# Graph layer: x also given transposed, ids and weights given as laid out, sums zeroed on POOL, two banks for the first layers of the prologue

## The chip, the cores and the metric

One core of a Trainium2 chip runs the kernel. The metric is the device time of one execution in microseconds, lower is better. Three runs of the kernel before gave 926.86, 929.87 and 931.82 us; the median is 929.87.

## What is computed

A graph of 6250 nodes with 128 features each and 100000 edges sorted by destination. In float32:

```python
hs, hd = h[src], h[dst]
e = jnp.concatenate([hs, hd], axis=1)
a1 = jnp.exp(jax.nn.relu(e @ W_att_1 + b_att_1))
...
att1 = jax.ops.segment_sum(a1, dst, num_segments=N)
...
avg_a = (a1 / att1[dst] + a2 / att2[dst] + a3 / att3[dst]) / 3.0
m = avg_a * relu(relu(relu(hs @ W_msg_1 + b_msg_1) @ W_msg_2 + b_msg_2) @ W_msg_3 + b_msg_3)
h_neigh = jax.ops.segment_sum(m, dst, num_segments=N) / jnp.maximum(deg, 1.0)
out = relu(concatenate([h, h_neigh], axis=1) @ W_c1 + b_c1) @ W_c2 + b_c2
x = layernorm(x + out)
```

The message of an edge depends on its source node alone, so it is worked out once for each node.

## The kernel before, in words

The kernel has two stages with a barrier of all engines between them (L587).

**The prologue** (L303 to L585) works out, for each node, a row of 131 numbers: the message and the three source halves of the attention logits. The rows go to a table in HBM, `message_table`. The 6250 nodes are taken in 13 chunks of 512 (four blocks of 128; the last chunk has 106 nodes). For each chunk SP loads x (L332). PE transposes it block by block (L536) into one bank, ACT copies that to `x_t` (L396), and SP stores `x_t` to a second table, `x_columns` (L347), which the final stage reads. PE does the first layer (L546), ACT adds the bias and takes the relu (L404), PE does the second layer (L557), DVE does bias and relu (`h2`, L470), and PE does the third layer with the logits, block by block (L581, L583). DVE copies the logits (L483, L484), adds the bias of the third layer (L487), and splits the destination halves of the logits into three bf16 parts with five chained small operations (`split_parts`, L276 and L278). ACT takes the relu of the rows (L409), SP stores them (L342), PE transposes the parts (L286), and ACT copies them to `split` (L414). The order on each engine is written out by hand: in its step s, PE transposes chunk s, does the first layer of chunk s-1, the second of s-2, the parts of s-5 and the third layer of s-3. The first and second layer have one bank each, so the next chunk's layer waits until the bank has been read.

Beside that, the prologue loads some thirty small pieces of ids, weights and biases with DMAs of their own (L313 to L371, L385). It turns the source ids into columns with transposes on PE and casts on DVE (L442, L446, L523), casts the destination ids (L498), makes constants on POOL (an identity, two ramps) that DVE casts (L448 to L452), and zeroes what the edge pass adds into: `acc` in pieces on ACT (L390) and DVE (L457), `sums_all` in pieces on DVE (L460), `counts` on POOL (L511). The pieces on DVE stand between the chained operations of `split_parts`.

**The edge pass** (from L940) takes the edges in units of two groups of 256. For each unit POOL gathers four times 128 rows from the message table with an indirect DMA (L948), into a ring of 12 units. PE spreads distances and logits, ACT and DVE make masks and weights, PE adds up messages by destination (L1028, L1032), and DVE adds the sums to `acc` and `sums_all` (L1335, L1338). POOL waits for the sums of the unit that had its ring slot. The first 76 groups (the "hot" ones) are counted instead of gathered and added by dense matmuls over all nodes. The final layers follow for the nodes that are complete. The program names the edge pass's own x columns `x_cols`; they come from `x_columns`.

Of the kernel before, what the change touches and what calls it, by code (L numbers as in the profile page):

```python
# [25 lines left out]

# [4 lines left out]
P = 128  # L31
HEADS = 3
WIN = 48
# [25 lines left out]
def gnn_program(nc, x, src, dst, w_msg, b_msg, w_att, b_att, w_c1, b_c1, w_c2, b_c2, table, hot_table, x_table, out):  # L59
# [4 lines left out]
    n_edges = src.shape[0]  # L64
# [36 lines left out]
    with ctx:  # L101
# [18 lines left out]
        w1 = sb("w1", [P, P])  # L120
        w2 = sb("w2", [P, P])
        w3 = sb("w3", [P, P])
        wc1 = sb("wc1", [P, 2, P])
        wc2 = sb("wc2", [P, P])
        w_logit = sb("w_logit", [P, 2 * HEADS])
        b1 = sb("b1", [P, 1])
        b2 = sb("b2", [P, 1])
        bc1 = sb("bc1", [P, 1])
        b3_all = sb("b3_all", [P, P])
        bc2_all = sb("bc2_all", [P, P])  # L130
        b_logit = sb("b_logit", [P, HEADS])
# [12 lines left out]
        zero_col = sb("zero_col", [P, 1])  # L144
# [13 lines left out]
        n_ids = 2 * n_rows * GROUP  # L158
# [20 lines left out]
        ids_i = fin[:, 0:n_ids].bitcast(i32).rearrange("p (j r e) -> p j r e", j=2, e=GROUP)  # L179
# [35 lines left out]
        src_f, _ = area(at, n_rows, GROUP)  # L215
        rows, at = area(at, 2, CHUNK, ROW)
        assert n_rows * GROUP <= 2 * CHUNK * ROW
        X_RING, T_RING = 4, 5


        acc_flat = acc[:, :, :].rearrange("p k n -> p (k n)")
        zeros = HEADS * n_pad
        act_share = zeros // (3 * n_chunks)
        dve_from = act_share * n_chunks
        dve_pieces = 4
        dve_share = -(-(zeros - dve_from) // (n_chunks * dve_pieces))
        sums_share = -(-n_pad // n_chunks)
        x_in, at = area(at, X_RING, CHUNK, P)
        x_t, at = area(at, T_RING, COLS)
# [3 lines left out]
        T_BANK, L1_BANK, L2_BANK, L3_BANK, LOGIT_BANK, PARTS_BANK = 0, 2, 3, 4, 6, 7  # L233
        IDS_BANKS = (1, PARTS_BANK)
        assert n_hot <= P < n_groups
        src_parts = (slice(0, 1), slice(1, n_rows))
        n_id_dmas = (full_groups // P + (full_groups % P > 0) + (tail_edges > 0))

        s_wb = [sem(f"s_wb{j}") for j in range(3)]
        s_wl = sem("s_wl")  # L240
        s_wu = sem("s_wu")
        s_x = [sem(f"s_x{c}") for c in range(n_chunks)]
        s_src0 = sem("s_src0")
        s_ids = [sem("s_src_in"), sem("s_dst_in")]
        s_idz = sem("s_idz")
        s_const = sem("s_const")
        s_cdve = sem("s_cdve")
        s_tr = sem("s_tr")
        s_xt = sem("s_xt")
        s_xs = [sem(f"s_xs{j}") for j in range(T_RING)]  # L250
# [12 lines left out]
        s_srcf = sem("s_srcf")  # L263
        s_srct = sem("s_srct")
        s_src = sem("s_src")
# [4 lines left out]
        def split_parts(dve, chain, blocks, fill=lambda step: None):  # L270


            value = per_node[:, blocks, 0:HEADS]
            for j in range(3):
                part = parts[:, blocks, j * HEADS:(j + 1) * HEADS]
                chain(dve.tensor_copy(part, value), lambda: fill(2 * j))  # L276
                if j < 2:
                    chain(dve.tensor_tensor(part_rest[:, blocks, :], value, part, ALU.subtract),  # L278
                          lambda: fill(2 * j + 1))
                    value = part_rest[:, blocks, :]  # L280
# [8 lines left out]
        def chained(eng, s):  # L289

            count = [0]

            def chain(instruction, between=lambda: None):
                count[0] += 1
                instruction.then_inc(s, 1)
                between()
                eng.wait_ge(s, count[0])
            return chain
# [4 lines left out]
        with nc.Block() as block:  # L303
            @block.sync
            def _(sp):
                def load_ids(j, ids, rows_of_ids, landed):

                    for r in rows_of_ids:
                        if r == n_rows - 1:
                            sp.wait_ge(s_idz, 2)  # L310
                        n = min(P, full_groups - r * P)
                        if n > 0:
                            sp.dma_start(ids_i[0:n, j, r, :],  # L313
                                         ids[r * P * GROUP:(r * P + n) * GROUP].rearrange("(p e) -> p e", e=GROUP)
                                         ).then_inc(landed, 16)
                        if tail_edges and r == full_groups // P:
                            p = full_groups % P
                            sp.dma_start(ids_i[p:p + 1, j, r, 0:tail_edges],
                                         ids[full_groups * GROUP:n_edges].rearrange("(p e) -> p e", p=1)
                                         ).then_inc(landed, 16)  # L320

                def load_x(c):
                    n = nodes_of(c)
                    if c >= X_RING:
                        sp.wait_ge(s_tr, c - X_RING + 1)
                    if n == COLS:
                        to = x_in[:, c % X_RING, :, :]
                        of = x[c * COLS:(c + 1) * COLS, :].rearrange("(i p) f -> p i f", p=P)
                    else:
                        assert n <= P  # L330
                        to, of = x_in[0:n, c % X_RING, 0, :], x[c * COLS:n_nodes, :]
                    sp.dma_start(to, of).then_inc(s_x[c], 16)  # L332
# [11 lines left out]
                def store_x(c):  # L344
                    n = nodes_of(c)
                    sp.wait_ge(s_xt, c + 1)
                    sp.dma_start(x_table[:, c * COLS:c * COLS + n], x_t[:, c % T_RING, 0:n]).then_inc(s_xs[c % T_RING],  # L347
                                                                                                      16)

                load_ids(0, src, range(1), s_src0)  # L350
                AHEAD = 7
                for c in range(n_chunks + AHEAD):
                    if c < n_chunks:
                        load_x(c)
                    if c == 1:
                        load_ids(0, src, range(1, n_rows), s_ids[0])
                    if c == 2:
                        sp.dma_start(w3[:, :], w_msg[2]).then_inc(s_wb[2], 16)
                        sp.dma_start(b3_all[:, :], b_msg[2].partition_broadcast(P)).then_inc(s_wb[2], 16)
                    if c == X_RING - 1:  # L360
                        for k in range(HEADS):
                            for h in range(2):
                                sp.dma_start(w_logit[:, h * HEADS + k:h * HEADS + k + 1],
                                             w_att[k][h * P:(h + 1) * P, :]).then_inc(s_wl, 16)
                            sp.dma_start(b_logit[:, k:k + 1], b_att[k].partition_broadcast(P)).then_inc(s_wl, 16)
                    if c == X_RING:
                        load_ids(1, dst, range(n_rows), s_ids[1])
                        for to, of in ((bc1[:, :], column(b_c1)), (bc2_all[:, :], b_c2.partition_broadcast(P)),
                                       (wc1[:, :, :], w_c1.rearrange("(h p) f -> p h f", p=P)),
                                       (wc2[:, :], w_c2)):  # L370
                            sp.dma_start(to, of).then_inc(s_wu, 16)  # L371
                    if 0 <= c - X_RING < n_chunks:
                        store_x(c - X_RING)
                    if c >= AHEAD:
                        store_rows(c - AHEAD)
                for j in range(2):
                    sp.wait_ge(s_tab[j], 16 * len(range(j, n_chunks, 2)))
                for j in range(T_RING):
                    sp.wait_ge(s_xs[j], 16 * len(range(j, n_chunks, T_RING)))

            @block.scalar
            def _(act):
                for to, of, s in ((w1, w_msg[0], s_wb[0]), (b1, column(b_msg[0]), s_wb[0]),
                                  (w2, w_msg[1], s_wb[1]), (b2, column(b_msg[1]), s_wb[1])):
                    act.dma_start(to[:, :], of).then_inc(s, 16)  # L385
                act.wait_ge(s_const, 2)
                for c in range(n_chunks + 5):
                    if c < n_chunks:
                        a = c * act_share
                        act.copy(acc_flat[:, a:a + act_share], zero_col[:, 0:1].to_broadcast([P, act_share]))  # L390
                        n = nodes_of(c)
                        act.wait_ge(s_tr, c + 1)
                        if c >= T_RING:
                            act.wait_ge(s_l3, c - T_RING + 1)
                            act.wait_ge(s_xs[c % T_RING], 16 * (c // T_RING))
# [1048 lines left out]
```

## Time and profile before

| what | value |
|---|---|
| median of three runs | 929.87 us |
| the profiled execution, its own time | 927.37 us |
| its span in the trace | 925.5 us |
| PE busy | 809.6 us (87%) |
| DVE busy | 685.0 us (74%) |
| POOL busy | 635.8 us (69%) |
| ACT busy | 436.6 us (47%) |
| mean granted clock of TensorE | 0.801 |

The profiled execution lasted 1.9 us longer than its span, which is the work of the trace alone. Engines: PE is TensorE (PEld its weight loads), DVE VectorE, ACT ScalarE, POOL GpSimd, SP SyncE. Busy shares are means over both stages and do not say which engine sets the end. PEclk is the clock that TensorE was granted, as a share of 2.4 GHz. A timeline row gives start, duration, engine, line, operation, what is written and read, and in brackets how long the engine stood idle before it and what ended that.

### The profile page before, as it was taken

To read this page: it belongs to the slowest core of one execution; us is meant where nothing else is said; L and a number is where in the kernel's file an instruction comes from. 1 tells how busy PE (TensorE), PEld (TensorE's weight loads), DVE (VectorE), ACT (ScalarE), POOL (GpSimd) and SP (SyncE) were. 2 spreads that over 40 slices of the span, in tenths; PEclk is the share of its full clock that TensorE was granted. 3 is DMA by queue.
4 is the path that set the end of the run, shared out by engine and by line. 5 is a ranking of instruction groups with operands and counts; after the bars stand their busy time and mean duration, and the time that the engine had idled before them with its cause. 6 is when DMAs were issued, how large, how long until landed. Compare 5 with 4: busy or idle time off the path is not lost.

```text
span 925.5 us, 17729 instructions
## 1 busy us (share of the span) xinstructions
PE 809.6 (87%) x5356; PEld 526.8 (57%) x5356; DVE 685.0 (74%) x2398; ACT 436.6 (47%) x943; POOL 635.8 (69%) x640
## 2 busy tenths in 40 slices
PE   7976889898989989999999999988888898887873
PEld 5753555555555545555555555766666565565652
DVE  5777888888888896556665666788887777886674
ACT  5643323222223656777777674444444444444221
POOL 2007777777777777777777777777777777777730
PEclk9995555555555699999999999888898887997677
DMA  7535222222222222222222223233333322323210
GB/s 211 170 98 64 60 53 54 53 55 53 51 56 54 59 62 65 65 69 65 65 65 63 64 62 101 71 94 85 95 90 90 85 72 67 86 53 82 52 51 17
DMA packets 61597, 67.79 MB, mean 73 GB/s; under 512 B 15032, under 2 KB 48344, under 8 KB 61496
## 3 DMA queue, kind: packets, MB, share of 16 engines
q0 software_dynamic: 20160, 42.30, 19.1%
q1 hardware_dynamic: 40760, 24.15, 8.9%
q8 instruction: 46, 0.75, 0.3%
q14 instruction: 55, 0.45, 0.2%
q10 hardware_dynamic: 576, 0.13, 0.1%
HBM read 56.85 MB, written 9.68 MB: 72 GB/s over the span
## 4 chain that ended last, share of the span: by engine, by line
POOL 39%; DVE 23%; issue 17%; PE 10%; DVEq 2%; DMA 1%; ACT 0%; POOLq 0%
POOL work L948 39%; DVE counts L1222 5%; DVE fin L1211 4%; PE bank L1028 4%; DVE work L1229 2%; DVE fin L1204 2%; DVE shared L1338 2%; DVE work L1320 2%; DVE work L1294 1%; PE bank L1062 1%; DMA work<-message_table,src_t 1%; PE bank L1066 1%; PE bank L1032 1%; DVE acc L1335 1%; PE bank L762 1%
## 5 line engine op out<-in xcount | busy, mean ns | idle before, releaser
L948 POOL DMA_INDIRECT work<-message_table,src_t x630 | 629.2, 999 | 243.9 <-issue 187.1
L1028 PE MATMUL bank<-work 128*128 128x144 f32 (+8 forms) x1260 | 280.4, 358 | 75.7 <-DVE work L1320 75.4
L1028 PEld LDWEIGHTS bank<-work 128*128 128x128 f32 x1260 | 216.7, 242 | 97.8 <-DVE work L1320 82.9
L1134 ACT ACTIVATE work<-work 128x12 f32<-128x12 f32 x158 | 33.4, 211 | 281.7 <-DVE work L1307 264.8
L1335 DVE TENSOR_TENSOR acc<-acc,bank 128x144 f32 (+8 forms) x315 | 82.8, 263 | 48.8 <-issue 18.4
L1126 ACT ACTIVATE work<-work,one_col 48x512 bf16<-48x512 bf16 x158 | 113.8, 720 | 5.1
L1123 ACT ACTIVATE work<-bank,less_col 48x512 bf16<-48x512 f32 x158 | 107.4, 680 | 0.0
L1320 DVE TENSOR_TENSOR work<-work 128x576 f32<-128x576 f32 (+8 forms) x158 | 93.3, 590 | 16.8 <-DVE work L1315 0.5
L1032 PE MATMUL bank<-work 128*4 128x48 f32 (+8 forms) x1260 | 101.7, 209 | 0.0
L1120 ACT CAST work<-bank 48x18 bf16<-48x18 f32 x158 | 25.5, 162 | 130.6 <-PE bank L1002 126.6
L1062 PE MATMUL bank<-fin,work 128*128 128x384 f32 (+1 forms) x196 | 78.8, 526 | 3.8 <-DVE fin L1237 3.8
L1303 DVE TENSOR_REDUCE work<-bank 128x12 f32<-128x36 f32 x158 | 29.9, 189 | 68.1 <-PE bank L1013 66.9
L998 PE MATMUL bank<-dist_near,ident_bf 128*48 128x256 bf16 x315 | 77.2, 335 | 2.4 <-ACT work L1123 1.7
L1032 PEld LDWEIGHTS bank<-work 128*4 128x4 f32 x1260 | 53.4, 89 | 41.3 <-issue 10.2
L1066 PE MATMUL bank<-fin,pick 128*4 128x256 f32 (+1 forms) x294 | 71.9, 381 | 0.0
L1338 DVE TENSOR_TENSOR shared<-shared,bank 4x48 f32 (+8 forms) x315 | 59.5, 189 | 5.4 <-issue 1.2
L1107 ACT ACTIVATE fin<-hot_ld,work 128x256 f32<-128x256 f32 (+1 forms) x147 | 63.2, 492 | 0.0
L1013 PEld LDWEIGHTS bank<-work 48*128 48x128 bf16 x630 | 26.6, 97 | 52.1 <-issue 47.4
L1046 PE MATMUL bank<-fin 128*128 128x294 bf16 (+2 forms) x152 | 56.0, 524 | 0.0
L1066 PEld LDWEIGHTS bank<-fin,pick 128*4 128x4 f32 (+1 forms) x294 | 21.6, 86 | 53.2 <-issue 28.2
L1294 DVE TENSOR_TENSOR work<-columns,dst_t 128x192 f32<-128x192 f32 (+8 forms) x158 | 48.0, 305 | 5.0
L1222 DVE TENSOR_TENSOR counts<-counts,bank 128x294 f32 (+2 forms) x76 | 45.0, 592 | 8.8 <-DVE counts L1222 7.6
(129 smaller groups left out, 969.9 us busy)
## 6 DMA issues: line engine op xcount, KB each, us to landing
work<-message_table,src_t POOLq DMA_INDIRECT x630, 2.5
message_table<-work SPq DMA_DIRECT2D x12, 262.0 KB, 3.8
work<-message_table SPq DMA_DIRECT2D x48, 65.5 KB
work<-in_x SPq DMA_DIRECT2D x12, 256.0 KB, 4.0
x_columns<-work SPq DMA_DIRECT2D x12, 256.0 KB, 4.2
fin<-in_x SPq DMA_DIRECT2D x11, 256.0 KB, 2.8
x_cols<-x_columns SPq DMA_DIRECT2D x11, 256.0 KB, 3.3
out<-fin SPq DMA_DIRECT2D x11, 256.0 KB, 2.3
```

Of the source, the lines that this page charges most:

```text
L948: pool.indirect_dma_start(out=gath[:, n % RING, j * TILES + h, :], out_offset=None, in_=table[:, :], in_offset=bass.IndirectOffsetOnAxis(a ...
L998: pe.matmul(bank[DIST_BANK][0:WIN, j * GROUP:(j + 1) * GROUP], ident_bf[:, p:p + 1].to_broadcast([P, WIN]), dist_near[:, r, :], start=True ...
L1028: pe.matmul(sums[:, at:at + HEADS * w], rows_here[:, t, 0:P], wt_of(i)[:, t, :], start=h == 0, stop=h == TILES - 1)
L1032: last = pe.matmul(sums[SUMS_AT:SUMS_AT + HEADS + 1, at + HEADS * w:at + HEADS * w + w], a_col[:, i % TWO, t, :], mask_of(i)[:, t, :], sta ...
L1062: pe.matmul(bank[hot_banks[h]][:, 0:HEADS * P], rows_here[:, 0:P], hot_wt[0:m, b % TWO, :, h * P:(h + 1) * P], start=b == 0, stop=end)
L1066: last = pe.matmul(sums, pick[0:m, k * (HEADS + 1):(k + 1) * (HEADS + 1)], hot_wt[0:m, b % TWO, k, :], start=b == 0 and k == 0, stop=False)
L1123: act.activation(gap[0:WIN, 0:n * GROUP], bank[DIST_BANK][0:WIN, 0:n * GROUP], ACT.Abs, bias=less_col[0:WIN, 0:1]).then_inc(s_gap, 1)
L1126: act.activation(hot[0:WIN, i % TWO, 0:n * GROUP], gap[0:WIN, 0:n * GROUP], ACT.Relu, bias=one_col[0:WIN, 0:1], scale=-1.0).then_inc(s_hot, 1)
L1222: dve.tensor_tensor(here, here, bank[SIDE_BANKS[g % 2]][:, 0:w * n_blocks].rearrange("p (b d) -> p b d", d=w), ALU.add).then_inc(s_cadd, 1)
L1320: dve.tensor_tensor(wt_of(i).rearrange("p t (k w) -> p t k w", w=w), mask_of(i).unsqueeze(2).to_broadcast([P, n, HEADS, w]), a_col[:, i % ...
L1335: dve.tensor_tensor(here, here, of[:, at:at + HEADS * w].rearrange("p (k w) -> p k w", w=w), ALU.add)
L1338: dve.tensor_tensor(here, here, of[SUMS_AT:SUMS_AT + HEADS + 1, at + HEADS * w:at + HEADS * w + w], ALU.add).then_inc(s_acc, 1)
```

## The change

- x comes in a second time, transposed (`x_t`, 128 x 6250). The prologue loads its chunks from there into a ring of five, so the transposes of x, their bank, the copies L396 and the stores L347 go. The final stage reads `x_t` in place of `x_columns`.
- The ids come in as the kernel uses them: the source ids transposed and padded (one DMA straight into `src_t`), the destination ids padded (one DMA). The transposes and casts of the source ids go.
- The weights come in as three arrays: `w_first` (first and second layer with biases, loaded by ACT), `w_rest` and `b_rows` (loaded by SP). SP issues x 0, x 1, `w_rest`, `b_rows`, x 2, dst, x 3, src, x 4, and then for each chunk the load five ahead and the store of its rows.
- `acc` and `sums_all` are each zeroed by one memset on POOL, ahead of its memset of `counts`. The pieces on ACT and DVE go.
- The first and the second layer each have two banks. PE's step s now has the first layer of chunk s, the second of s-1, the parts of s-4 and the third layer of s-2.

```diff
 @block.sync
+                load_x(0)
+                load_x(1)
+                sp.dma_start(rest_w[:, :], w_rest).then_inc(s_wu, 16)
+                sp.dma_start(row_b[:, :], b_rows.partition_broadcast(P)).then_inc(s_wu, 16)
+                load_x(2)
+                sp.dma_start(ids_i[:, :, :], dst).then_inc(s_ids, 16)
+                load_x(3)
+                sp.dma_start(src_t[:, :, :], src).then_inc(s_src, 16)
+                load_x(4)
+                for c in range(n_chunks):
+                    if c + T_RING < n_chunks:
+                        load_x(c + T_RING)
+                    store_rows(c)
...
 @block.scalar
-                        act.copy(acc_flat[:, a:a + act_share], zero_col[:, 0:1].to_broadcast([P, act_share]))
...
-                        act.copy(x_t[:, c % T_RING, 0:n], bank[T_BANK][:, 0:n]).then_inc(s_xt, 1)
...
 @block.vector
+                chain(dve.memset(pick[:, 0:(HEADS + 1) ** 2:HEADS + 2], 1.0))
+                dve.wait_ge(s_const, 3)
+                chain(dve.tensor_copy(ident_bf[:, :], ident[:, :]))
+                dve.wait_ge(s_const, 4)
                 chain(dve.tensor_copy(less_col[:, :], less_col_i[:, :]))
-                chain(dve.tensor_copy(ident_bf[:, :], ident[:, :]))
                 chain(dve.tensor_copy(columns[:, :], columns_i[:, 0:WIN]))
...
+                    if s == 0:
+                        dve.wait_ge(s_wu, 32)
+                        dve.tensor_copy(iota16[:, :], columns_i[:, :]).then_inc(s_counts, 1)
+                    if s == 3:
+                        dve.wait_ge(s_ids, 16)
+                        dve.tensor_copy(dst_left[:, :, :], ids_i[:, :, :]).then_inc(s_dst, 1)
...
-                        split_parts(dve, split_chain, mine,
-                                    lambda step: zero(d * dve_pieces + step) if step < dve_pieces else zero_sums(d))
+                        split_parts(dve, split_chain, mine)
...
 @block.gpsimd
+                pool.iota(columns_i[:, :], pattern=[[1, hot_cols]], base=0,
+                          channel_multiplier=0).then_inc(s_const, 1)
+                pool.memset(acc[:, :, :].rearrange("p k n -> p (k n)"), 0.0).then_inc(s_zero, 1)
+                pool.wait_ge(s_zero, 1)
+                pool.memset(sums_all[:, :], 0.0).then_inc(s_zero, 1)
+                pool.wait_ge(s_zero, 2)
                 pool.wait_ge(s_counts, 1)
-                pool.memset(counts_flat[:, :].bitcast(f32)[:, :], 0.0).then_inc(s_counts, 1)
+                pool.wait_ge(s_cdve, 5)
+                pool.memset(counts_flat[:, :].bitcast(f32)[:, :], 0.0).then_inc(s_zero, 1)
...
 @block.tensor
-                            last = pe.transpose(bank[T_BANK][:, i * P:i * P + m],
-                                                x_in[0:m, c % X_RING, i, :], ident[0:m, 0:m])
...
+                        if c >= 2:
+                            pe.wait_ge(s_h1, c - 1)
+                        pe.matmul(bank[L1_BANKS[c % 2]][:, 0:n], w1[:, :], x_ring[:, c % T_RING, 0:n],
+                                  start=True, stop=True).then_inc(s_l1, 1)
...
+                        if c >= 2:
+                            pe.wait_ge(s_h2, c - 1)
+                        pe.matmul(bank[L2_BANKS[c % 2]][:, 0:n], w2[:, :], h1[:, c % 2, 0:n],
                                   start=True, stop=True).then_inc(s_l2, 1)
```

## Rows read from the trace of the kernel before

**Rows 1.** The page, part 4: the chain that ended last, by engine

```profile
POOL 39%; DVE 23%; issue 17%; PE 10%; DVEq 2%; DMA 1%; ACT 0%; POOLq 0%
```

**Rows 2.** The waits of POOL, whole span (us in total, times, longest us)

```profile
POOL work L948 <- issue: 187.1, 614, 0.3
POOL work L948 <- POOLq L587: 52.2, 1, 52.2
...
POOL work L948 <- PE bank L1032: 4.6, 15, 0.3
```

**Rows 3.** The timeline of POOL, 0 to 86 us (start, duration, engine, line, operation)

```profile
1.60 0.28 POOL L508 TENSOR_SCALAR_AFFINE_SELECT ident<-ident 128x128 f32<-128x128 f32 x1
12.48 5.33 POOL L511 MEMSET counts<- 128x6272 f32 x1 [10.60 <-DVE fin L452]
69.99 1.11 POOL L948 DMA_INDIRECT work<-message_table,src_t  x1 [52.18 <-POOLq L587]
71.40 1.38 POOL L948 DMA_INDIRECT work<-message_table,src_t  x1 [0.30 <-issue]
73.09 0.94 POOL L948 DMA_INDIRECT work<-message_table,src_t  x1 [0.31 <-issue]
```

**Rows 4.** The timeline of PE, one steady chunk of the prologue

```profile
25.21 0.63 PE L536 MATMUL bank<-ident,work 128*128 128x128 f32 x4
25.69 1.02 PE L546 MATMUL bank<-work,w 128*128 128x512 f32 x2
26.55 1.02 PE L557 MATMUL bank<-work,w 128*128 128x512 f32 x2
27.50 0.39 PE L286 MATMUL bank<-ident_bf,parts 128*9 128x128 bf16 x4
27.82 0.49 PE L581 MATMUL bank<-w,work 128*128 128x128 f32 x2
...
29.62 0.64 PE L536 MATMUL bank<-ident,work 128*128 128x128 f32 x4
```

**Rows 5.** Busy time by stretch (length, then each engine, PEclk, DMA share, GB/s)

```profile
25.55:29.89 4.34, 4.34 (x30) 2.99 (x29) 3.27 (x15) 2.83 (x5) 0.00 (x0) 1.00 0.67 191
...
66.00:69.00 3.00, 0.27 (x1) 0.09 (x1) 0.97 (x5) 0.41 (x2) 0.00 (x0) 0.50 0.07 19
```

**Rows 6.** The timeline of PE, start of the prologue and third layers

```profile
4.87 1.12 PE L536 MATMUL bank<-ident,work 128*128 128x128 f32 x4
...
7.63 1.92 PE L546 MATMUL bank<-work,w 128*128 128x512 f32 x2
...
11.34 1.02 PE L546 MATMUL bank<-work,w 128*128 128x512 f32 x2
...
15.21 0.39 PE L581 MATMUL bank<-w,work 128*128 128x128 f32 x2
...
23.41 0.49 PE L581 MATMUL bank<-w,work 128*128 128x128 f32 x2
...
60.21 0.49 PE L581 MATMUL bank<-w,work 128*128 128x128 f32 x2
```

**Rows 7.** The timeline of DVE: casts of the prologue, one of the edge pass

```profile
11.39 0.23 DVE L449 CAST ident_bf<-ident 128x128 bf16<-128x128 f32 x1
...
12.01 0.42 DVE L452 CAST fin<-counts 128x490 f16<-128x490 int32 x1
13.33 0.75 DVE L470 TENSOR_SCALAR work<-bank,b 128x512 f32<-128x512 f32 x1 [0.91 <-PE bank L557]
...
71.97 0.69 DVE L1161 TENSOR_SCALAR dist_near<-work 128x1024 bf16<-128x1024 f32 x1
```

**Rows 8.** Groups of instructions from 20 to 60 us (busy us, mean ns, idle before)

```profile
L457 DVE MEMSET acc<- 128x243 f32 x36 | 9.4, 261 | 0.0
...
L460 DVE MEMSET shared<- 4x485 f32 x9 | 4.2, 462 | 1.4 <-issue 1.2 <-PE bank L557 0.2
```

**Rows 9.** The timeline of ACT at the end of the prologue

```profile
65.39 0.31 ACT L409 ACTIVATE work<-work 106x128 f32<-106x128 f32 x1 [1.17 <-DVE work L487]
```

More of the change, by code:

```diff
@@ L25 @@
 import math
+import numpy as np
 import concourse.bass as bass
@@ L56, with gnn_program @@
 REGS = 16
-def gnn_program(nc, x, src, dst, w_msg, b_msg, w_att, b_att, w_c1, b_c1, w_c2, b_c2, table, hot_table, x_table, out):
+def gnn_program(nc, x, x_t, src, dst, w_first, w_rest, b_rows, table, hot_table, out, n_edges):
     f32, bf16, i32 = mybir.dt.float32, mybir.dt.bfloat16, mybir.dt.int32
@@ L268, in gnn_program, with split_parts @@
         SPLIT_STEPS = 5
-        def split_parts(dve, chain, blocks, fill=lambda step: None):
+        def split_parts(dve, chain, blocks):
             value = per_node[:, blocks, 0:HEADS]
@@ L275, in split_parts @@
                 part = parts[:, blocks, j * HEADS:(j + 1) * HEADS]
-                chain(dve.tensor_copy(part, value), lambda: fill(2 * j))
+                chain(dve.tensor_copy(part, value))
                 if j < 2:
-                    chain(dve.tensor_tensor(part_rest[:, blocks, :], value, part, ALU.subtract),
-                          lambda: fill(2 * j + 1))
+                    chain(dve.tensor_tensor(part_rest[:, blocks, :], value, part, ALU.subtract))
                     value = part_rest[:, blocks, :]
@@ L291, in chained, with chain @@
             count = [0]
-            def chain(instruction, between=lambda: None):
+            def chain(instruction):
                 count[0] += 1
                 instruction.then_inc(s, 1)
-                between()
                 eng.wait_ge(s, count[0])
@@ L305, in _ @@
             def _(sp):
[L306 to L320, printed above, removed]
                 def load_x(c):
                     n = nodes_of(c)
[L324 to L332, printed above, removed]
+                    if c >= T_RING:
+                        sp.wait_ge(s_l3, c - T_RING + 1)
+                    sp.dma_start(x_ring[:, c % T_RING, 0:n], x_t[:, c * COLS:c * COLS + n]).then_inc(s_x[c], 16)
                 def store_rows(c):
@@ L342, in store_rows @@
                     sp.dma_start(to, of).then_inc(s_tab[c % 2], 16)
[L344 to L375, printed above, removed]
@@ L376, in _ @@
                 for j in range(2):
                     sp.wait_ge(s_tab[j], 16 * len(range(j, n_chunks, 2)))
[L378 to L379 removed]
+                sp.wait_ge(s_src, 16)
             @block.scalar
             def _(act):
[L383 to L385 removed]
@@ L386, in _ @@
[L386 to L389, printed above, removed]
-                        act.copy(acc_flat[:, a:a + act_share], zero_col[:, 0:1].to_broadcast([P, act_share]))
[L391 to L395, printed above, removed]
-                        act.copy(x_t[:, c % T_RING, 0:n], bank[T_BANK][:, 0:n]).then_inc(s_xt, 1)
-                    if 1 <= c <= n_chunks:
-                        n = nodes_of(c - 1)
-                        act.wait_ge(s_l1, c)
-                        if c == 1:
-                            act.wait_ge(s_wb[0], 32)
-                        if c >= 3:
-                            act.wait_ge(s_l2, c - 2)
-                        act.activation(h1[:, (c - 1) % 2, 0:n], bank[L1_BANK][:, 0:n], ACT.Relu,
+                act.dma_start(first_w[:, :], w_first).then_inc(s_wa, 16)
@@ L405, in _ @@
+                for s in range(n_chunks + 4):
+                    if s < n_chunks:
+                        c, n = s, nodes_of(s)
+                        if c == 0:
+                            act.wait_ge(s_wa, 16)
+                        act.wait_ge(s_l1, c + 1)
+                        if c >= 2:
+                            act.wait_ge(s_l2, c - 1)
+                        act.activation(h1[:, c % 2, 0:n], bank[L1_BANKS[c % 2]][:, 0:n], ACT.Relu,
                                        bias=b1[:, 0:1]).then_inc(s_h1, 1)
-                    if 0 <= c - 4 < n_chunks:
-                        d, nb, m = c - 4, blocks_of(c - 4), min(nodes_of(c - 4), P)
+                    if 0 <= s - 3 < n_chunks:
+                        d = s - 3
+                        nb, m = blocks_of(d), min(nodes_of(d), P)
@@ L418, in _ @@
             def _(dve):
-                for j in range(2):
-                    dve.memset(ids_i[:, j, n_rows - 1, :], int(DONE) * j).then_inc(s_idz, 1)
                 chain = chained(dve, s_cdve)
@@ L510, in _ @@
                 pool.wait_ge(s_counts, 1)
-                pool.memset(counts_flat[:, :].bitcast(f32)[:, :], 0.0).then_inc(s_counts, 1)
+                pool.wait_ge(s_cdve, 5)
+                pool.memset(counts_flat[:, :].bitcast(f32)[:, :], 0.0).then_inc(s_zero, 1)
             @block.tensor
             def _(pe):
-                pe.wait_ge(s_const, 5)
-                def transpose_src(n):
-                    pe.wait_ge(s_srcf, n + 1)
-                    pe.wait_ge(s_src, n * TILES)
-                    for h in range(TILES):
-                        for r in range(n_rows)[src_parts[n]]:
-                            last = pe.transpose(bank[IDS_BANKS[h]][:, r * P:(r + 1) * P],
-                                                src_f[:, r, h * P:(h + 1) * P], ident[:, :])
-                        last.then_inc(s_srct, 1)
@@ L875, in load @@
                 n = min(nb * P, n_nodes - b * P)
-                sp.dma_start(x_cols[:, c % 2, 0:n], x_table[:, b * P:b * P + n]).then_inc(s_xg[c % 2], 16)
+                sp.dma_start(x_cols[:, c % 2, 0:n], x_t[:, b * P:b * P + n]).then_inc(s_xg[c % 2], 16)
             for c in range(2):
@@ L1419, with laid_out @@
         "L0_gnn_W_c1", "L0_gnn_b_c1", "L0_gnn_W_c2", "L0_gnn_b_c2"]
+def laid_out(v):
+    n_edges = v["src"].shape[0]
+    n_groups = -(-n_edges // GROUP)
+    n_rows = -(-n_groups // P)
+    src = np.zeros(n_groups * GROUP, v["src"].dtype)
+    src[:n_edges] = v["src"]
+    dst = np.full(n_rows * P * GROUP, int(DONE), v["dst"].dtype)
+    dst[:n_edges] = v["dst"]
+    columns = lambda names: [v[f"L0_gnn_{name}"].reshape(P, -1) for name in names]
+    halves = lambda name: list(v[f"L0_gnn_{name}"].reshape(2, P, -1))
+    att = [halves(f"W_att_{k}") for k in (1, 2, 3)]
+    return {
+        "x": v["x"],
+        "x_t": v["x"].T,
+        "src": src.reshape(n_groups, TILES, P).transpose(2, 1, 0),
+        "dst": dst.reshape(n_rows, P, GROUP).transpose(1, 0, 2),
+        "w_first": np.concatenate(columns(["W_msg_1", "W_msg_2", "b_msg_1", "b_msg_2"]), axis=1),
+        "w_rest": np.concatenate(columns(["W_msg_3"]) + halves("W_c1") + columns(["W_c2"]) + [a[0] for a in att]
+                                 + [a[1] for a in att] + columns(["b_c1"]), axis=1),
+        "b_rows": np.concatenate([v[f"L0_gnn_{name}"].reshape(-1)
+                                  for name in ("b_msg_3", "b_c2", "b_att_1", "b_att_2", "b_att_3")]),
+    }
 def kernel(**inputs):
-    import numpy as np
     import concourse.bacc as bacc
@@ L1428 @@
     arrays, a = {}, {}
-    for name in _INS:
-        v = np.ascontiguousarray(inputs[name])
-        arrays[f"in_{name}"] = v
-        a[name.replace("L0_gnn_", "")] = nc.dram_tensor(
-            f"in_{name}", v.shape, mybir.dt.from_np(v.dtype), kind="ExternalInput").ap()
+    for name, v in laid_out({name: np.asarray(inputs[name]) for name in _INS}).items():
+        arrays[f"in_{name}"] = np.ascontiguousarray(v)
+        a[name] = nc.dram_tensor(f"in_{name}", v.shape, mybir.dt.from_np(v.dtype), kind="ExternalInput").ap()
     n, d = inputs["x"].shape
@@ L1436 @@
     hot_table = nc.dram_tensor("hot_logits", (HEADS * HOT * P,), mybir.dt.float32, kind="Internal").ap()
-    x_table = nc.dram_tensor("x_columns", (d, n), mybir.dt.float32, kind="Internal").ap()
     out = nc.dram_tensor("out", (n, d), mybir.dt.float32, kind="ExternalOutput").ap()
-    gnn_program(nc, a["x"], a["src"], a["dst"], [a[f"W_msg_{k}"] for k in (1, 2, 3)],
-                [a[f"b_msg_{k}"] for k in (1, 2, 3)], [a[f"W_att_{k}"] for k in (1, 2, 3)],
-                [a[f"b_att_{k}"] for k in (1, 2, 3)], a["W_c1"], a["b_c1"], a["W_c2"], a["b_c2"], table, hot_table, x_table, out)
+    gnn_program(nc, a["x"], a["x_t"], a["src"], a["dst"], a["w_first"], a["w_rest"], a["b_rows"], table, hot_table, out,
+                inputs["src"].shape[0])
     r = run_bass_kernel_spmd(nc, [arrays], core_ids=[0])
```

163 lines of the change are left out of this document (46 added, 117 removed).

## The prediction

> **What bounds the kernel now.** I read the chain of waits first. POOL heads it and the gathers of L948 are nearly all of its share [rows 1]; DVE's share comes from the first half of the edge pass. The waits of POOL say how firm that is: 614 gaps of 0.30 us between gathers are its own issue, one wait of 52.2 us is the prologue, and waiting for the sums (PE L1032) took 4.6 us in all, never over 0.3 us at once [rows 2]. So from its first gather at 69.99 us [rows 3] POOL gathers without a pause, and the edge pass is as long as 630 gathers. The change edits nothing there except where `x_cols` comes from. Its worth is the shift of that first gather, which waits for the barrier, which waits for the last store of message rows.
>
> In the prologue PE is the bound: in a steady chunk it is busy 4.34 of 4.34 us, DVE 3.27, ACT 2.83 [rows 5]. The timeline of one chunk gives the steps from start to start: transposes of x 0.48, first layer 0.86, second 0.95, parts 0.32, third layer with logits 1.80, together 4.41 [rows 4]. POOL does almost nothing until the barrier: one memset of 5.33 us [rows 3].
>
> **The change part by part, without POOL.** *Transposes of x, L396, store of x_table:* 0.48 us of PE goes, a chunk becomes 3.93. ACT loses its copies and DVE its fills, neither sets the pace. Between the third layer of chunk 2 (before: 23.41) and of chunk 11 (60.21) lay 36.8 us [rows 6]; now seven steps of 3.93, then 3.25 (first layer of the 106-node chunk) and 2.3 (no first layer), 0.3 for the logits bank: 33.4, so **-3.4**.
> *Start:* the src transposes and some twenty small DMAs go. The first x and the first weights, issued at about 0.7, land at about 4.3, by the nearest row (the first x tile was used at 4.87 [rows 6]). Behind them on SP's queue stand the other weights, dst and src, 512 and 400 KB ahead of x tiles 3 and 4; these are needed after 10 us at the earliest, and each later x load has two PE steps, 7.9 us, of lead. I cost that at 0; without this cover it is a landing, some 3.5 us, once. PE starts slow: the first L546, at 7.63, took 1.92 us, the next, at 11.34, 1.02 [rows 6], so until about 10.8 us (an estimate between the two) PE ran at nearly half pace, the lower of its levels. With that, L1(0) 4.3 to 6.2, L1(1) and L2(0) to 9.4, L1(2) and L2(1) to 12.0, then the third layer of chunk 0, against 15.21 [rows 6]; that of chunk 2 would come 7.5 us later, at 19.5 against 23.41: **-3.9**.
> *Two banks* each for the first layers: PE does not idle for these banks in the steady chunk [rows 4, 5], so 0 (at most the start's waits, already in the sum).
> *End:* the four fills L457 and one L460 that DVE does between the casts of each chunk go. In the last chunks DVE sets the pace; their whole length is 4 x 0.261 + 0.462 = 1.5 us [rows 8], and part of it filled waits: between 0 and 1.5, I take **-1.0** before the last ACT row at 65.39 [rows 9], after which store and barrier stay.
> Sum: -8.3 us.
>
> **The zeroing on POOL.** Its one memset took 5.33 us for 6272 elements, 0.85 ns each [rows 3]. Now it zeroes `acc` (3 x 6304 = 18912: 16.1 us), `sums_all` (6304: 5.4 us), then `counts`: 26.8 us in the first 55, no engine waits for it by a semaphore, and POOL has the time. By waits alone it costs nothing.
>
> But it stands beside DVE's casts from SBUF to SBUF, which no row of before does with a memset: the casts were over at 12.43, POOL's memset started at 12.48 [rows 3, 7]. Those casts are of a special form: 490 elements took 0.42 us, 512 out of PSUM 0.75 [rows 7], so they move nearly two elements where the other moves one. And that form shuts POOL out: the gather that began at 71.40 took 1.38 instead of 0.94 and ended at 72.78, 0.12 us after the SBUF-to-SBUF L1161 that DVE ran from 71.97 to 72.66 [rows 3, 7]. So the two take turns there, a whole instruction at a time. The row shows POOL waiting for DVE; the reverse is not shown. From this side the bounds are: DVE goes through POOL's memset, 0 us; or DVE waits for the memset's end. I take the second, since in the row nothing gave way in mid-instruction, and here POOL is first by far: `acc` starts at about 1.9 (after the affine select [rows 3]), DVE's first such cast, `ident_bf`, stands behind some forty small memsets of `wide` and `cap`.
>
> The Trainium skill, "SBUF — State Buffer", section "Who interferes with whom", states that whichever of GpSimd and a two-port VectorE instruction issues first holds the shared ports for its whole instruction and the other fully blocks. By that rule the sum is the one below; by the row's own direction alone (POOL gives way) it would be -8.3. No row of before shows the blocked direction.
>
> Worked out: `acc` to 18.0; `ident_bf` 0.23; POOL's next memset gets in while DVE sees to its semaphore, 18.2 to 23.6; then `less_col`, `columns` to 24.0; h2 of chunk 0, 0.75 [rows 7], to 24.8. DVE executes in order, so h2 stood behind the casts all along, and PE, which has done L1(2) and L2(1) by 12.0, waits for it: idle for 12.8 us. After the last row of the prologue PE's granted clock was 0.50 with PE busy 0.27 of 3.0 us [rows 5], so it resumes at the lower level, 1.2 GHz, and I give it 6 us there, as at the start (4.87 to about 10.8). Third layer of chunk 0: 1.80 x 1.8 = 3.3, to 28.1; L1(3) and L2(2) 3.2, to 31.3; third layer of chunk 1 to 33.1; L1, L2 and parts 2.1: chunk 2 at 35.2. The `counts` memset (25.2 to 30.6, after `iota16`) holds up the first split until 30.6, inside that time. Against 23.41: **+11.8**. With -3.4 and -1.0: **+7.4 us**. Without the lower level it is +4.5.
>
> The profiled execution took 927.37 (span 925.5, 1.9 around it), 2.5 under the median 929.87. 927.37 + 7.4 = 934.8; on the median's scale 937.
>
> **Rivals.** (1) *DVE goes through the memsets*, or POOL gives way: -8.3, 921.5. For it: POOL was the one that waited in the only row there is. Against: a memset of 16 us is one instruction. It also holds if only part of the casts are of that form. (2) *Only the first memset blocks fully*: DVE gets its three casts in at 18, h2 at 19.4, and only `iota16` and the first split wait; chunk 2 at about 31.6: +3.8, 933.7; with a still finer alternation anything down to -5. (3) *PE stays at the lower level* through the prologue: steps of about 7.5 instead of 3.93 for ten chunks, +35: 970. The clock in the edge pass is a matter of the same kind, but there POOL sets the end. (4) *The change does not do what it says:* the banks, as above, 0.
>
> **How the numbers follow.** Blocked: 0.66, own range 932 to 942. Rival 1: 0.20. Rival 2: 0.10. Rival 3: 0.04. A measurement of this kernel can tell about 0.5%, 4.65 us: under 925.2 is faster, over 934.5 slower. Faster: 0.20 and 0.03 of rival 2. Slower: 0.04 and 0.49 of the blocked case; its 0.17 with little or no time at the lower level falls within, with 0.07 of rival 2. The range must reach into rival 1, since 0.24 left out would be too much: 919.5 to 943.
>
> **What would show it.** Right: in the profile after, DVE's `ident_bf` cast starts late or lasts to about 18 us, the next cast to about 23.6, PE has a gap of more than 10 us before its third layer and then doubled durations, steps of 3.93 us follow, and the first gather comes at about 77 us. The number of gathers, their 0.30 us gaps and the stretch from first gather to the end stay. Wrong: casts of 0.2 us within the first 5 us and a first gather at about 62 (rival 1); an x tile awaited by PE; or POOL waiting for sums in the edge pass, which would break the claim that the shift goes through to the end.

## The result and the profile after

The kernel became slower. Ten runs gave a median of 934.21 us (933.0 to 938.15), ten of the kernel before 927.13 us: a ratio of 1.0078, with a 95% interval of 1.0058 to 1.0098, or 7.1 us: a small difference, but clear of the noise. The profiled execution took 934.67 us, its span is 930.7 us.

The timeline of POOL in the changed kernel:

```profile
1.83 15.86 POOL L410 MEMSET acc<- 128x18912 f32 x1
17.75 5.34 POOL L412 MEMSET shared<- 4x6304 f32 x1
24.36 5.32 POOL L416 MEMSET counts<- 128x6272 f32 x1 [1.27 <-DVE fin L375]
78.53 1.11 POOL L825 DMA_INDIRECT work<-message_table,src_t  x1 [48.84 <-POOLq L464]
```

The memset of `acc` (L410) runs from 1.83 to 17.69, that of `sums_all` (L412) until 23.09, that of `counts` (L416) from 24.36 to 29.68. POOL is done 49 us before its first gather; that gather comes at 78.53 where it came at 69.99 [rows 3], 8.5 us later.

The timeline of VectorE beside these memsets:

```profile
3.28 14.49 DVE L357 CAST ident_bf<-ident 128x128 bf16<-128x128 f32 x1
17.81 0.15 DVE L359 CAST less_col<-less_col_i 128x1 f32<-128x1 int32 x1
17.99 5.15 DVE L360 CAST columns<-counts 128x48 f32<-128x48 int32 x1
23.18 0.75 DVE L371 TENSOR_SCALAR work<-bank,first_w 128x512 f32<-128x512 f32 x1
23.84 0.41 DVE L375 CAST fin<-counts 128x490 f16<-128x490 int32 x1
...
28.42 1.30 DVE L252 CAST parts<-per_node 128x12 bf16<-128x12 f32 x1
```

The cast of `ident_bf` (L357), 0.23 us before [rows 7], is on record for 14.49 us and ends at 17.77, 0.08 us after POOL's first memset. The cast of `columns` (L360) lasts 5.15 us and ends at 23.14, 0.05 us after the second. The first cast of the split (L252) lasts 1.30 us and ends at 29.72, 0.04 us after the third. Others go at their usual length: L371, which reads PSUM, takes its 0.75 us [rows 7] between the second and the third memset, and its next run 0.74 us (24.16 to 24.90) beside the third. The one-element cast L359 ran beside the second memset and took 0.15 us.

The timeline of PE:

```profile
4.38 3.43 PE L428 MATMUL bank<-work,first_w 128*128 128x512 f32 x4 [4.38 <-DMA work<-in_x_t]
8.54 1.13 PE L435 MATMUL bank<-work,first_w 128*128 128x512 f32 x2 [0.73 <-ACT work L324]
...
24.07 0.76 PE L457 MATMUL bank<-rest_w,work 128*128 128x128 f32 x2 [12.54 <-DVE work L371]
...
27.48 2.06 PE L428 MATMUL bank<-work,first_w 128*128 128x512 f32 x2
29.32 1.92 PE L435 MATMUL bank<-work,first_w 128*128 128x512 f32 x2
...
35.06 0.49 PE L457 MATMUL bank<-rest_w,work 128*128 128x128 f32 x2
...
36.87 1.11 PE L428 MATMUL bank<-work,first_w 128*128 128x512 f32 x2
37.81 1.02 PE L435 MATMUL bank<-work,first_w 128*128 128x512 f32 x2
```

PE waits 12.54 us for `h2` of chunk 0 (L371). Then L428 and L435 take 2.06 and 1.92 us, where at 36.87 and 37.81 they take 1.11 and 1.02. Busy time by stretch shows why (length, then each engine, PEclk):

```profile
11.60:24.00 12.40, 0.00 (x0) 0.00 (x0) 12.30 (x5) 0.00 (x0) 11.44 (x2) 0.60 0.03 10
24.07:31.00 6.93, 6.93 (x20) 4.89 (x21) 3.60 (x10) 1.21 (x2) 5.32 (x1) 0.50 0.13 38
...
35.06:69.09 34.03, 34.03 (x216) 23.51 (x214) 20.78 (x77) 14.49 (x26) 0.00 (x0) 1.00 0.39 113
```

In the wait PE's busy time is 0 and its granted clock falls to a mean of 0.60; from 24.07 to 31.00 PE is busy throughout at 0.50, the lower of its two levels, 1.2 GHz; from 35.06 on it is 1.00. The third layer of chunk 2 starts at 35.06 where it was at 23.41, that of chunk 11 nine steps later, 34.0 us in place of 36.8 [rows 6].

The waits of POOL over the span (us in total, times, longest us):

```profile
POOL work L825 <- issue: 185.9, 610, 0.3
...
POOL work L825 <- PE bank L909: 5.8, 19, 0.3
```

As before [rows 2], POOL hardly waits for sums (5.8 us in all, at most 0.3 at once). From first to last gather it takes 817.95 us (819.94 before), and 34.3 us follow (35.6 before). That is why the profiled execution is only 5.2 us longer in its span, with a first gather 8.5 us later. The times differ by more than the spans, 7.3 us for the two profiled executions: outside the span lie 4.0 us here and 1.9 before. Over all executions on record the median of that part is 3.8 us for the changed kernel and 2.4 for the kernel before. So it is not the same for both, and "the work of the trace alone", as the section on the time before has it, is not borne out; what it consists of is open.

### The profile page after: what moved, and what is told of

It reads as the page before. It is cut to its first block, busy times and chain, and to the rows that moved or that the text cites. A ratio compares the mean times of both kernels' runs of the same rounds, so it can differ in the third digit from the quotient of the medians.

```text
span 930.7 us, 17454 instructions
## 1 busy us (share of the span) xinstructions
PE 802.4 (86%) x5299; PEld 520.0 (56%) x5299; DVE 688.9 (74%) x2325; ACT 423.0 (45%) x917; POOL 655.0 (70%) x641
## 4 chain that ended last, share of the span: by engine, by line
PE 37%; DVE 31%; issue 10%; POOL 9%; DVEq 3%; DMA 1%; ACT 0%; POOLq 0%
PE bank L905 11%; POOL work L825 9%; PE bank L939 7%; PE bank L943 7%; DVE counts L1099 5%; DVE fin L1088 4%; PE bank L909 4%; DVE work L1197 3%; DVE shared L1215 3%; PE bank L875 2%; DVE work L1171 2%; DVE fin L1081 2%; DVE fin L717 2%; PE bank L639 2%; DVE work L1106 2%
## 5 line engine op out<-in xcount | busy, mean ns | idle before, releaser
L905 PE MATMUL bank<-work 128*128 128x144 f32 (+8 forms) x1260 | 277.3, 355 | 76.2 <-DVE work L1197 76.1
L639 PE MATMUL bank<-rest_w,acc 128*128 128x128 f32 x294 | 48.6, 327 | 6.1 <-DVE fin L717 5.4
```

What stands on the lines that cost most here:

```text
L905: pe.matmul(sums[:, at:at + HEADS * w], rows_here[:, t, 0:P], wt_of(i)[:, t, :], start=h == 0, stop=h == TILES - 1)
```

## The experiments

All times are medians; the kernel before ran beside each on the same chip: 926.96 us beside e1 to e4 and 928.46 beside e5 to e8, which ran on another chip. So times of the two groups are compared by their distance from the kernel before. "First gather" is the start of the first POOL gather in the profile.

| kernel | us | ratio to before, 95% interval | first gather |
|---|---|---|---|
| before | 927 to 928 | | 69.99 |
| after | 934.21 | 1.0058 to 1.0098 | 78.53 |
| e1 zeroing in pieces | 917.66 | 0.9888 to 0.9942 | 62.07 |
| e2 zeroing undone | 920.93 | 0.9916 to 0.9959 | 62.73 |
| e3 zeroing alone | 940.46 | 1.0123 to 1.0189 | 84.07 |
| e4 forms | 938.5 (one run) | | 78.19 |
| e5 thirds | 934.27 | 1.0045 to 1.0093 | 77.21 |
| e6 one bank each | 920.37 | 0.9888 to 0.9943 | 65.24 |
| e7 PE kept busy | 932.64 | 1.0020 to 1.0067 | 74.93 |
| e8 warm start | 917.6 | 0.9856 to 0.9918 | 62.09 |

The theory: a VectorE cast from SBUF to SBUF waits for the end of the POOL memset that is running. Its rivals: the amount of zeroing on POOL, not the length of one instruction, is what delays; or the new loads and the new order of layers do.

**e1, the memsets cut into pieces.**

```diff
-pool.memset(acc[:, :, :].rearrange("p k n -> p (k n)"), 0.0).then_inc(s_zero, 1)
-pool.wait_ge(s_zero, 1)
...
+for at in range(0, n, share):
+    zeroed[0] += 1
+    pool.memset(of[:, at:min(at + share, n)], 0.0).then_inc(s_zero, 1)
+    pool.wait_ge(s_zero, zeroed[0])
...
```

> The changed kernel with POOL's three memsets cut into 48, 16 and 16 pieces of about 0.34 us, POOL waiting for each. Theory (a VectorE cast out of SBUF waits for the POOL memset that is running, for its whole length): casts last at most about 0.5 us, no PE gap of 12 us, third layer of chunk 0 at about 12.5 us, first gather 6 to 8 us ahead of the kernel before, time 918 to 922. Rival (what delays is the amount of zeroing on POOL beside VectorE, however cut): casts together still lose some 20 us, time as the changed kernel, about 934.

Its timelines of POOL and of VectorE:

```profile
1.83 23.79 POOL L416 MEMSET acc<- 128x394 f32 x48
25.68 7.62 POOL L416 MEMSET shared<- 4x394 f32 x16
33.36 7.67 POOL L416 MEMSET counts<- 128x392 f32 x16
62.07 1.11 POOL L832 DMA_INDIRECT work<-message_table,src_t  x1 [21.04 <-POOLq L471]
```

```profile
3.28 0.52 DVE L357 CAST ident_bf<-ident 128x128 bf16<-128x128 f32 x1
...
10.67 0.59 DVE L375 CAST fin<-counts 128x490 f16<-128x490 int32 x1
...
14.06 0.50 DVE L252 CAST parts<-per_node 128x12 bf16<-128x12 f32 x1
```

POOL now zeroes until 41.03 in place of 29.68, yet these casts last at most 0.59 us (the longest of the prologue, L378 at 19.62, lasts 0.78 and 0.68 in the changed kernel), and the third layer of chunk 0 starts at 11.42. The first gather is 7.9 us ahead of the kernel before and 16.5 ahead of the changed one; 917.66 us is the best of all with e8, and just under what was expected. The rival that counts the amount of zeroing falls.

**e2, the zeroing of the two sums undone**, back on ScalarE and VectorE in pieces; only `counts` stays on POOL.

```diff
-pool.memset(acc[:, :, :].rearrange("p k n -> p (k n)"), 0.0).then_inc(s_zero, 1)
...
-pool.memset(sums_all[:, :], 0.0).then_inc(s_zero, 1)
...
+act.copy(acc_flat[:, a:a + act_share], zero_col[:, 0:1].to_broadcast([P, act_share]))
...
+split_parts(dve, split_chain, mine,
+            lambda step: zero(d * dve_pieces + step) if step < dve_pieces else zero_sums(d))
```

> The changed kernel with the zeroing of the two sums put back on ScalarE and VectorE as in the kernel before; only the counts memset of 5.3 us stays on POOL. Theory: the ident_bf cast takes 0.2 us at about 3.3; the counts memset still holds up the first split cast by some 3 us, beside PE work; time 918 to 923. Rival (the delay comes from the new loads or the new order of layers): still 930 or more.

The timeline of VectorE:

```profile
3.28 0.23 DVE L370 CAST ident_bf<-ident 128x128 bf16<-128x128 f32 x1
...
3.73 0.19 DVE L373 CAST columns<-counts 128x48 f32<-128x48 int32 x1
...
13.70 1.79 DVE L260 CAST parts<-per_node 128x12 bf16<-128x12 f32 x1
```

`ident_bf` and `columns` take 0.23 and 0.19 us, the first split cast 1.79 us (it runs beside the `counts` memset, which lasts from 10.14 to 15.46; 3 us of holding up were expected), and the first gather came at 62.73. With all the rest of the change in place the kernel is faster than before, so the loads and the order of layers are not what delays.

**e3, the zeroing alone, in the kernel before.**

```diff
-act.copy(acc_flat[:, a:a + act_share], zero_col[:, 0:1].to_broadcast([P, act_share]))
...
+pool.memset(acc_flat[:, :], 0.0).then_inc(s_zero, 1)
+pool.wait_ge(s_zero, 1)
+pool.memset(sums_all[:, :], 0.0).then_inc(s_zero, 1)
```

(and VectorE's pieces left out)

> The kernel before with only the zeroing of the two sums moved to POOL, two memsets at the start. Theory: the first cast of the source ids (it stands at 3.7 us) lasts until about 17.9, the second until about 23.3, PE's first transposes wait for the first of them; the third layer of chunk 0 goes from 15.2 to about 32, the first gather is 14 to 17 us later, time 941 to 945. Rival (no blocking): VectorE and ScalarE lose their fills, time 926 to 927.

The timelines of POOL and of VectorE:

```profile
1.84 15.85 POOL L509 MEMSET acc<- 128x18912 f32 x1
17.74 5.38 POOL L511 MEMSET shared<- 4x6304 f32 x1
```

```profile
3.67 14.16 DVE L442 CAST work<-fin 128x256 f32<-128x256 int32 x1
18.42 0.50 DVE L446 CAST src_t<-bank 128x128 int32<-128x128 f32 x2 [0.59 <-PE bank L526]
18.84 4.70 DVE L442 CAST work<-fin 128x768 f32<-128x768 int32 x1
```

The two casts of the source ids last 14.16 and 4.70 us, until 17.83 and 23.54 (0.29 and 0.56 us in the kernel before). Between them L446, a cast out of PSUM, runs beside the second memset and is not held up: two take 0.50 us, as in the kernel before (0.51). The third layer of chunk 0 starts at 30.08, the first gather at 84.07, 14.1 us later than before; the time, 940.46, is 13.5 us above the median beside it and just under the 941 that was expected.

**e4, which forms are held up:** three instructions ahead of the `ident_bf` cast, into a tile that is not in use yet.

```diff
+chain(dve.tensor_tensor(hot_ld[:, 0, 0:P], flat[:, 0:P], flat[:, 19:19 + P], ALU.add))
+chain(dve.tensor_reduce(hot_ld[:, 1, 0:1], flat[:, 0:P], AX, ALU.max))
+chain(dve.tensor_copy(hot_ld[:, 2, 0:1], flat[:, 0:1]))
```

> The changed kernel with three more VectorE instructions ahead of the ident_bf cast, while POOL's first memset runs: an add of two SBUF operands of 128 elements, a max reduction of 128 elements, a copy of one element, written to a tile that is not in use yet. Theory (only the form that moves two elements at once is shut out): they take 0.2 to 0.4 us each, ident_bf still ends at about 17.8, time as the changed kernel. Rival (POOL's memset shuts out every VectorE read of SBUF, or every two-operand one): the add lasts until 17.7.

The timeline of VectorE, while the memset of `acc` runs:

```profile
3.28 0.29 DVE L358 TENSOR_TENSOR hot_ld<-per_node 128x128 f32<-128x128 f32 x1
3.61 0.28 DVE L359 TENSOR_REDUCE hot_ld<-per_node 128x1 f32<-128x128 f32 x1
3.93 0.15 DVE L360 COPY hot_ld<-per_node 128x1 f32<-128x1 f32 x1
4.12 13.66 DVE L361 CAST ident_bf<-ident 128x128 bf16<-128x128 f32 x1
```

An add of two SBUF operands, a reduction and a copy of one element pass in 0.29, 0.28 and 0.15 us; the cast behind them waits 13.66 us, to 17.78. So the memset shuts out one form and not VectorE as such. The time of this single run, 938.5, says nothing about that: its first gather comes at 78.19, about as in the changed kernel, and what it is longer by lies behind it.

**e5, the first memset in thirds** (the loop of e1 with 3 pieces for `acc` and one each for the others).

> The changed kernel with the first memset alone cut, into one for each of its three parts (5.3 us each), then the two others as they were. Theory (a cast waits for the one memset that is running, and no longer): ident_bf ends at about 7.2 instead of 17.8, the columns cast at about 12.6, iota16 at about 18.3, the first split cast at about 23.3, a later cast of the same split at about 28.6; VectorE meets five memsets in place of three, so most of the time stays lost; time 929 to 933. Rival (a cast waits until POOL has nothing left to do): as the changed kernel, 934, with ident_bf until 17.8.

The casts of VectorE:

```profile
3.28 3.98 DVE L357 CAST ident_bf<-ident 128x128 bf16<-128x128 f32 x1
...
7.49 5.15 DVE L360 CAST columns<-counts 128x48 f32<-128x48 int32 x1
...
13.34 4.93 DVE L375 CAST fin<-counts 128x490 f16<-128x490 int32 x1
...
19.60 4.00 DVE L252 CAST parts<-per_node 128x12 bf16<-128x12 f32 x1
...
23.84 5.14 DVE L252 CAST parts<-part_rest 128x12 bf16<-128x12 f32 x1
```

POOL's five memsets end at 7.19, 12.60, 18.00, 23.56 and 28.94. Each of the five casts ends 0.03 to 0.27 us after one of them: 7.26, 12.64, 18.27, 23.60 and 28.98, as expected, which settles that the wait is for the running instruction and not for POOL to be done. The time, 934.27, is outside what was expected: VectorE meets five memsets, PE pauses three times (1.48, 1.91 and 4.90 us), and its third layer of chunk 2 (at 30.43) and both layers after it ran at the lower level, which I had not counted.

**e6, one bank for each of the first layers**, on e1.

```diff
-L1_BANKS, L2_BANKS = (0, 1), (2, 5)
+L1_BANKS, L2_BANKS = (0, 0), (2, 2)
...
-if c >= 2:
-    pe.wait_ge(s_h1, c - 1)
+if c >= 1:
+    pe.wait_ge(s_h1, c)
...
```

> e1_pool_pieces with one bank for each of the first two layers, as in the kernel before. Theory (the second bank is worth nothing in the steady chunk, where PE does not wait for it, and something at the start, where the first layer of chunk 1 would now wait for ScalarE's table load and eviction of chunk 0): steps of 4.02 us stay, first gather 0 to 2 us later than in e1, time 917 to 920. Rival (the banks carry the pace): steps of 4.5 us or more, 7 us slower than e1.

The timeline of PE:

```profile
4.18 2.05 PE L435 MATMUL bank<-work,first_w 128*128 128x512 f32 x2 [4.18 <-DMA work<-in_x_t]
8.45 2.05 PE L435 MATMUL bank<-work,first_w 128*128 128x512 f32 x2 [2.21 <-ACT work L324]
...
14.60 0.39 PE L464 MATMUL bank<-rest_w,work 128*128 128x128 f32 x2
...
22.02 0.49 PE L464 MATMUL bank<-rest_w,work 128*128 128x128 f32 x2
...
26.04 0.49 PE L464 MATMUL bank<-rest_w,work 128*128 128x128 f32 x2
```

The first layer of chunk 1 waits 2.21 us for ScalarE (table load and eviction) and then still takes 2.05 us; the two pairs of matmuls behind it take 1.92 us each (from 10.29 and 11.99), so PE also stays longer at the slower pace. The third layer of chunk 0 starts at 14.60 instead of 11.42. After that the steps are 4.02 us, as with two banks (22.02 to 26.04). The first gather is 3.2 us later than in e1, where 0 to 2 were expected, and the time, 920.37, a little over the expected end. So the second banks bring the first gather forward by some 3 us, all of it at the start. The times show less: e6 is 8.1 us under the kernel before beside it and e1 9.3, and the two ratios are both 0.9915.

**e7, PE kept busy through its wait**, in the changed kernel.

```diff
+for _ in range(14):
+    pe.matmul(bank[L3_BANK + 1][:, 0:COLS], w1[:, :], x_ring[:, 0, 0:COLS], start=True, stop=True)
 pe.wait_ge(s_h2, c + 1)
```

> The changed kernel with 14 matmuls of 128x512 ahead of the third layer of chunk 0, into a bank that is free then, so that PE works through the 12 us in which it stood waiting; their results are not used. Theory (the wait costs twice, the second time because PE comes out of it at the lower level): the third layer of chunk 0 takes 1.8 us instead of 3.4 from its start at about 24.1, that of chunk 2 starts 2.5 to 3.5 us earlier than at 35.1, time 930 to 932. Rival (the level does not matter since VectorE is held until 29.7 by the counts memset): third layer of chunk 2 at 34 or later, time 934.

The timeline of PE:

```profile
11.83 12.18 PE L451 MATMUL bank<-work,first_w 128*128 128x512 f32 x28
23.99 0.49 PE L460 MATMUL bank<-rest_w,work 128*128 128x128 f32 x2
...
25.79 1.10 PE L428 MATMUL bank<-work,first_w 128*128 128x512 f32 x2
...
31.60 0.46 PE L460 MATMUL bank<-rest_w,work 128*128 128x128 f32 x2
```

The casts are held as in the changed kernel, but the third layer of chunk 0 takes 1.80 us (23.99 to 25.79) instead of 3.41, and that of chunk 2 starts at 31.60, 3.5 us earlier. The first gather comes 3.6 us earlier; the time, 932.64, is a little above what was expected and 4.2 us over the kernel before beside it, where the changed kernel was 7.1 over its own. PE's granted clock shows that it was the level:

```profile
23.99:31.60 7.61, 7.59 (x45) 5.24 (x45) 6.37 (x14) 1.90 (x3) 5.33 (x1) 1.00 0.34 89
```

It is 1.00 over the stretch in which the changed kernel had 0.50. So of the 8.5 us by which the first gather moved, some 3.6 are the lower level after the wait.

**e8, a warm start for PE and an early table load**, on e1.

```diff
+act.activation(spread[:, 0, 0:1], ident[:, 0:1], ACT.Relu)
...
+for _ in range(12):
+    pe.matmul(bank[PARTS_BANK][:, 0:P], ident[:, :], ident[:, :], start=True, stop=True)
```

> e1_pool_pieces with 12 small matmuls on the identity while PE waits for its first data (their results are not used), and a one-element relu on ScalarE at the start, so that its table is loaded before the first layer ends. Theory (the start runs at PE's lower level and waits 1.3 us for the table): the first layer of chunk 0 is faster than 1.9 us or the level rises 2 us earlier, third layer of chunk 0 at 9 to 10.5 instead of 11.4, first gather 1 to 2.5 us earlier than in e1, time 915 to 917. Rival (the start is set by the loads): first gather as in e1, 62.1.

The timeline of PE:

```profile
1.46 4.95 PE L431 MATMUL bank<-ident 128*128 128x128 f32 x24 [1.46 <-POOL ident L408]
6.24 1.88 PE L440 MATMUL bank<-work,first_w 128*128 128x512 f32 x4
...
11.11 0.38 PE L469 MATMUL bank<-rest_w,work 128*128 128x128 f32 x2
```

The small matmuls last until 6.41, 2.4 us longer than the wait for the data in e1 (4.05), so the first layers start later, then run at the pace of the higher level (1.88 us for two, against 3.75 in e1). The third layer of chunk 0 starts at 11.11, 0.3 us earlier than in e1, and the end of the prologue loses that again: the first gather is at 62.09. The third layer, the first gather and the time, 917.6, all missed what was expected (9 to 10.5, 1 to 2.5 us earlier, 915 to 917). The time is 10.9 us under the kernel before beside it, with an interval that overlaps that of e1. Too many small matmuls were tried; what fewer would bring stays open.

## Why the prediction held, and where it did not

**The blocking** is shown: by the casts that end 0.03 to 0.42 us after a memset's end (after, e2, e3, e5), and by its going away when the memset is cut (e1) or taken off POOL (e2). What is left of a cast when the memset ends grows with the cast: 0.08 us of the 0.23 of `ident_bf`, 0.27 of the 0.42 of the cast to `fin` (L375 in e5), 0.42 of the 0.56 of the 768-element L442 in e3. In each of these it is 0.14 to 0.15 us less than the cast takes alone. So the cast does nearly all its work behind the memset: it waits, and is not merely slowed. The Trainium skill, "SBUF — State Buffer", section "Who interferes with whom", has the loser wait for the whole instruction of the one who was first; the 14.49 us of `ident_bf` are that, in the direction that no row of before showed. The same section of the Trainium skill has an instruction with two SBUF inputs wait only for a GpSimd instruction that reads SBUF; the add of e4 (0.29 us beside a memset) agrees. Rival 2 falls with the 5.15 us of `columns` beside the second memset, rival 3 with the granted clock of 1.00 from 35.06 on.

**The working of the blocked case.** `acc` to 18.0: measured 17.69. Second memset to 23.6: 23.09; `less_col` was to wait for it too, but its one element passed. PE idle 12.8: 12.54. Third layer of chunk 0 in 3.3 us: 3.41. Third layer of chunk 2 at 35.2: 35.06. What was not right came behind it. The steps are 4.02 us and not 3.93: the first layer takes 0.94 us from start to start (36.87 to 37.81) where the rows before gave 0.86, so that term is -2.8 and not -3.4. With one bank each (e6) it takes 0.94 as well, so the banks are not the reason. In e1 it takes 0.86 right behind a second layer (9.70 to 10.56) and 0.94 behind the six-column matmuls of the third (13.12 to 14.06), as in every steady chunk; why was not tested. The end (third layer of chunk 11 to the last ACT row) became 0.4 us shorter and not 1.0. The first gather was to come at about 77 and came at 78.53: it moved by 8.5 us and not 7.4. That the medians differ by 7.1, so near to 7.4, is partly luck: in the profiled executions the stretch from the first gather to the end of the span was 3.3 us shorter (852.2 against 855.5), and 2.1 us more lay outside the span. The 2.8 us between 937 and the measured 934.21 are another matter, nearly all of them the median of the kernel before, 927.13 over ten runs where three had given 929.87. Over the runs here the edge pass took 814 to 820 us from first to last gather and 852.0 to 856.7 to the span's end, in no order that goes with the changes; why it varies was not looked into.

**The part without POOL,** -8.3, was rival 1's price. e1 is that case: its first gather is 7.9 us ahead of the kernel before and its time 9.3 us. The pieces of the sum were off in the same two steps, -2.8 and -0.6 where it had -3.4 and -1.0, and the start was worth -4.6 (third layer of chunk 2 at 18.84) in place of -3.9; the errors partly cancel.

**The second banks** were put at 0 in the steady chunk, which e6 confirms, and "at most the start's waits"; those waits are 3.2 us of the first gather, more than the phrase lets one think.

**The lower level** was given 6 us and made 2.9 of the 7.4 us; it lasted 6.9 us, and e7 puts it at 3.5 on the path. **That the shift goes through** is borne out over 22 us of first gathers: from 62.07 (917.66) over 69.99 (927) and 78.53 (934) to 84.07 (940.46), to within the few us by which the edge pass varies.

## What to carry to other kernels

An instruction put on an idle engine is free only if no instruction of another engine has to wait for it, and such a wait need not show as a semaphore: look for the longest single instruction on POOL and for VectorE's casts from SBUF to SBUF beside it, and cut the long one into pieces (e1) or take it off POOL (e2). Here the same zeroing on the same engine costs 16 us more in three instructions than in 80. A wait that leaves PE idle has a second price, the slower matmuls behind it (3.5 us in e7).

## What the runs showed of the hardware

- Over how many partitions the memset writes did not matter: the one over 4 partitions (`sums_all`) held the cast of `columns` for 5.15 us as the one over 128 held `ident_bf`.
- Casts of 12 elements in steps (L252) wait as well: 4.00 and 5.14 us in e5. A single element passes (0.15 us).
- Cutting a memset costs POOL itself: 48 pieces took 23.79 us where one took 15.86, 0.43 us each where a 48th of that is 0.33, and 0.06 us between two, where POOL waits for its own semaphore.
- The granted clock reads 1.00 at the start of both kernels (4.30 to 8.00 us in the changed one), but two first layers in a row took 3.43 us from 4.38 on (the changed kernel) where a single one takes 1.11 at 36.87, and L546 of the kernel before took 1.92 us at 7.63 and 1.02 at 11.34 [rows 6]: here durations tell the pace at a kernel's start better than the recorded clock.
